# Three layers in one program: a quantised layer, an expert layer and a Haar layer, with the third expert matmul token-major

## What was changed

Three programs become one. Each engine runs twelve steps, -2 to 9, of eight slots, one for each expert; in step c it works on the experts of chunk c, on the Haar layer of chunk c-1, on the expert layer's input and routing of chunk c+1 and on the quantised layer of chunk c+2. The middle four steps are a loop of two turns. Two PSUM banks (`a`, `b`) are passed around among several uses in a fixed order. The third matmul takes the tokens as its stationary side and writes its result token-major; VectorE adds it to `xt` tile by tile with the gate as a scalar of each partition, for each expert. The relu after the second matmul moves to ScalarE.

```diff
+    E, HC, TP = Router.E, 4, CTOK // 2
+    FIRST, LOOP, LAST = -2, range(2, 6), NC + 1
+        h1, h2, y0, y1, up0, up1, a_bank, b_bank = core.banks(ctx, "l23", "h1 h2 y0 y1 up0 up1 a b".split())
+        router = Router(core, ctx, "l3c", kept=True)
+        a = Turns(a_bank, a_freed, [("out", 1), ("turn", 1), ("score", 1), ("turnq", 2)], FIRST, LOOP)
+        b = Turns(b_bank, b_freed, [("sums", -1), ("down", -1), ("change", -1)], FIRST, LOOP)
...
             # GpSimd
+                        if e == 0 and has(c, -1):
+                            norm_f.rstd_of(pool, c - 1, 1 - k)
+                        if e == 2 and has(c, 1):
+                            norm_x.rstd_of(pool, c + 1, 1 - k)
+                        if e == 3 and has(c, 2):
+                            norm_q.rstd_of(pool, c + 2, k)
+                        if e == 6 and has(c, 2):
+                            finish(c + 2, k)
...
             # VectorE
-                        nc.vector.scalar_tensor_tensor(hidden2[:, e % 2, :], h2[:], 0.0, weight_bc[:, e % 2, :], ALU.max,
-                                                       ALU.mult).then_inc(hidden2_ready, 1)
+                def add_experts(c, k, e):
+                    n = E * c + e
+                    ve.wait_ge(y_ready, n + 1)
+                    if e == 0:
+                        ve.wait_ge(router.parts_done, c + 1)
+                    else:
+                        ve.wait_ge(added, CT * n)
+                    for i in range(CT):
+                        tile = core.xt[:, c * CT + i, :]
+                        nc.vector.scalar_tensor_tensor(tile, y_bank[e % 2][:, i * P:(i + 1) * P], router.combine[:, k, i, e:e + 1],
+                                                       tile, ALU.mult, ALU.add).then_inc(added, 1)
...
+                        if has(c):
+                            add_experts(c, k, e)
+                        if e == 0 and has(c, -2):
+                            add_change(c - 2)
+                        if e == 0 and has(c, -1):
+                            moments_f(c - 1, 1 - k)
+                        if e == 1 and has(c, 1):
+                            add_q(c + 1)
+                        if e == 1 and has(c, -1):
+                            normalise_f(c - 1, 1 - k)
+                            add_input(c - 1, 1 - k)
+                        if e == 2 and has(c, 1):
+                            moments_x(c + 1, 1 - k)
+                        if e == 3 and has(c, 1):
+                            normalise_x(c + 1, 1 - k)
+                        if e == 3 and has(c, 2):
+                            moments_q(c + 2, k)
+                        if e == 4 and has(c, 2):
+                            normalise_q(c + 2, k)
+                        if e == 5 and has(c, 2):
+                            quantise_x(c + 2, k)
+                        if e == 6 and has(c, 1):
+                            router.route(ve, c + 1, 1 - k, logits, logits_ready, [0, 1])
+                        if e == 7 and has(c, 1):
+                            router.route(ve, c + 1, 1 - k, logits, logits_ready, [2])
...
             # ScalarE
+                def relu2(c, e):
+                    act.wait_ge(h2_ready, E * c + e + 1)
+                    nc.scalar.activation(hidden2[:, e % 2, :], h2[:], ACT.Relu).then_inc(hidden2_ready, 1)
...
+                        if e + 2 < E and has(c):
+                            relu1(c, e + 2)
+                        if e + 2 >= E and has(c, 1):
+                            relu1(c + 1, e + 2 - E)
+                        if e + 1 < E and has(c):
+                            relu2(c, e + 1)
+                        if e + 1 == E and has(c, 1):
+                            relu2(c + 1, 0)
+                        if e == 2 and has(c, -1):
...
+                            columns_f(c - 1, 1 - k)
+                        if e in (3, 4) and has(c, -1):
+                            gelu(c - 1, 1 - k, e - 3)
+                        if e == 4 and has(c, 1):
+                            columns_x(c + 1, 1 - k)
+                        if e == 6 and has(c, -1):
+                            copy_change(c - 1, 1 - k)
+                        if e == 6 and has(c, 1):
                             router.exponentials(act, c + 1)
+                        if e == 7 and has(c, 2):
+                            columns_q(c + 2, k)
...
             # TensorE
-                    nc.tensor.matmul(spread[:], w["const_select"][:, e, :], weight_t[:, k, :], start=True, stop=True
-                                     ).then_inc(spread_ready, 1)
...
-                    mm = nc.tensor.matmul(y_bank[k][:], w["l3c_w3"][:, e, :], hidden2[:, e % 2, :],
-                                          start=(e == 0), stop=(e == E - 1))
+                    wait_reuse(pe, added, CT * (E * c + e - 1))
+                    for i in range(CT):
+                        mm = nc.tensor.matmul(y_bank[e % 2][:, i * P:(i + 1) * P], hidden2[:, e % 2, i * P:(i + 1) * P],
+                                              w["l3c_w3"][:, e, :], start=True, stop=True)
+                    mm.then_inc(y_ready, 1)
...
                     for e in range(E):
+                        if e + 2 < E and has(c):
                             layer1(c, k, e + 2)
+                        if e + 2 >= E and has(c, 1):
                             layer1(c + 1, 1 - k, e + 2 - E)
+                        if has(c):
+                            layer3(c, e)
+                        if e + 1 < E and has(c):
+                            layer2(c, e + 1)
+                        if e + 1 == E and has(c, 1):
+                            layer2(c + 1, 0)
+                        if e == 0 and has(c, 1):
...
+                            out_q(c + 1, 1 - k)
+                        if e == 2 and has(c, -1):
+                            add_pairs(c - 1, 1 - k)
+                        if e in (3, 4) and has(c, -1):
+                            up(c - 1, 1 - k, e - 3)
+                        if e == 4 and has(c, 1):
                             turn_x(c + 1, 1 - k)
+                        if e == 5 and has(c, 1):
                             score(c + 1, 1 - k)
+                        if e in (5, 6) and has(c, -1):
+                            down(c - 1, 1 - k, e - 5)
+                        if e == 7 and has(c, -1):
+                            turn_change(c - 1, 1 - k)
+                        if e == 7 and has(c, 2):
+                            turn_q(c + 2, k)
...
-LAYERS = [layer0_conv, layer01, layer1_ffn, layer2_conv, layer2_ffn, layer3_conv, layer3_ffn]
+LAYERS = [layer0_conv, layer01, layer1_ffn, layer2_conv, layer23]
```

More of the change, by code:

```diff
@@ L1556, in _, with __init__, exact, count @@
                 fuse(GROUPS - 1, 1)
-def layer2_ffn(core):
+class Turns:
+    def __init__(self, bank, freed, uses, first, loop):
+        self.bank, self.freed, self.uses, self.first, self.loop = bank, freed, uses, first, loop
+    def exact(self, name, step):
+        total = 0
+        for s in range(self.first, step + 1):
+            for n, ahead in self.uses:
+                total += 0 <= s + ahead < NC
+                if s == step and n == name:
+                    return total
+        raise ValueError(name)
+    def count(self, name, chunk):
+        ahead = dict(self.uses)[name]
+        if isinstance(chunk, int):
+            return self.exact(name, chunk - ahead)
+        at = [self.exact(name, s) for s in self.loop]
+        each = at[1] - at[0]
+        assert at == [at[0] + each * n for n in range(len(at))]
+        return each * chunk + at[0] - each * (self.loop[0] + ahead)
+    def have(self, eng, name, chunk):
+        eng.wait_ge(self.freed, self.count(name, chunk))
+    def free(self, eng, name, chunk):
+        wait_reuse(eng, self.freed, self.count(name, chunk) - 1)
+def layer23(core):
     nc, w = core.nc, core.w
+    E, HC, TP = Router.E, 4, CTOK // 2
+    FIRST, LOOP, LAST = -2, range(2, 6), NC + 1
     LARGEST, SMALLEST, EXPONENT = 448.0, 2.0 ** -6, 0x7F800000
     ROUND = 1.5 * 2.0 ** 20
+    fc1, fc1_b, fc2, fc2_b = (w[f"l3f_{n}"] for n in ("fc1", "fc1_b", "fc2", "fc2_b"))
     with ExitStack() as ctx:
-        xn = core.sbuf(ctx, "l2f_xn", [P, 2, CT, C])
+        qxn = core.sbuf(ctx, "l2f_xn", [P, 2, CT, C])
         power = core.sbuf(ctx, "l2f_power", [P, 2, CT * C])
@@ L1577, in layer2_ffn @@
         bias16 = core.sbuf(ctx, "l2f_bias16", [P, C], BF16)
[L1578 to L1582, removed]
-        with nc.Block() as block:
+        xn = core.sbuf(ctx, "l3c_xn", [P, 2, CT, C])
@@ new lines, in layer23 @@
+        xc = core.sbuf(ctx, "l3c_xc", [P, 2, CTOK])
+        hidden1 = core.sbuf(ctx, "l3c_hidden1", [P, 2, CTOK])
+        hidden2 = core.sbuf(ctx, "l3c_hidden2", [P, 2, CTOK])
+        fxn = core.sbuf(ctx, "l3f_xn", [P, 2, CT, C])
+        pair_sum = core.sbuf(ctx, "l3f_pair_sum", [P, 2, TP])
+        hidden = core.sbuf(ctx, "l3f_hidden", [P, 2, HC, TP])
```

(179 more changed lines are left out.)

169 lines of the change are left out of this document (87 added, 82 removed).

## The program it belongs to

```python
t = t + _L2_ffn_ref(_ln_t(t), ...)   # qdq to fp8-e4m3 values, one 128x128 matmul, bias
x = x + _L3_conv_ref(_ln_c(x), ...)  # 8 experts of three 128x128 matmuls, top 2 of a softmax
t = t + _L3_ffn_ref(_ln_t(t), ...)   # Haar transform, 128 -> 512 gelu -> 64 on its low part

# _L3_conv_ref
probs = softmax(tokens @ gate_w); rw, sel = top_k(probs, 2); rw = rw / rw.sum(-1)
combine = (one_hot(sel, e) * rw[..., None]).sum(axis=1)
h1 = relu(einsum('td,edh->eth', tokens, w1))
h2 = relu(einsum('eth,ehg->etg', h1, w2))
y = einsum('etg,egf->etf', h2, w3)
out = einsum('etf,te->tf', y, combine)
```

## Where the time went without the edit

| | |
|---|---|
| profiled execution, device time | 1420.69 us |
| its span in the profile | 1418.9 us |
| TensorE matmuls busy | 1067.2 us (75%) |
| VectorE busy | 1007.9 us (71%) |
| ScalarE busy | 621.9 us (44%) |
| GpSimd busy | 520.2 us (37%) |
| quantised layer, expert layer, Haar layer | from 1046.5, 1121 and 1358 us to the end at 1418.9 us |
| relu times gate on VectorE (L1755), 64 of them | 44.3 us, 692 ns each |

### One profiled run, no edit

One profiled execution on the slowest core, in us unless ns is written; L12 is line 12 of the kernel. 1 busy time (PEld: TensorE's weight loads), 2 busy tenths in 40 slices (PEclk: granted clock), 3 DMA queues, 4 the chain that ended last, 5 costly groups with the idle time before them and its releaser, 6 DMA issues. The chain is left out here.

```text
span 1418.9 us, 16405 instructions
## 1 busy us (share of the span) xinstructions
PE 1067.2 (75%) x4090; PEld 570.8 (40%) x4090; DVE 1007.9 (71%) x2302; ACT 621.9 (44%) x995; POOL 520.2 (37%) x433
## 2 busy tenths in 40 slices
PE   5598887787888787888858553687851299999978
PEld 4365433433434343444322121475630134434357
DVE  5443889989998999899896787457789634434345
ACT  0136574565565655754745532241520133444434
POOL 1102455646655556556564564114015300000011
PEclk9799998899878988988955555795885599999989
DMA  5000788779777778687886996200000000000001
GB/s 176 4 1 0 195 206 200 179 170 220 185 174 186 179 188 203 167 203 192 203 212 160 218 240 154 82 0 1 1 0 0 0 0 1 1 0 0 0 8 52
DMA packets 50752, 154.71 MB, mean 109 GB/s; under 512 B 10370, under 2 KB 12260, under 8 KB 50428
## 3 DMA queue, kind: packets, MB, share of 16 engines
q1 hardware_dynamic: 45904, 149.84, 43.7%
q10 hardware_dynamic: 4780, 4.13, 0.9%
HBM read 143.46 MB, written 10.49 MB: 108 GB/s over the span
## 5 line engine op out<-in xcount | busy, mean ns | idle before, releaser
L589 POOL TENSOR_TENSOR l1c_read<-l1c_state,l1c_c 128x512 f32<-128x512 f32 x256 | 328.4, 1285 | 317.3 <-DVE l1c_state L721 310.8
L721 DVE TENSOR_TENSOR_SCAN l1c_state<-l_dec_bank,l1c_inflow 128x512 f32<-128x512 f32 x256 | 310.9, 1215 | 37.1 <-ACT l_dec_bank L857 36.9
L857 ACT ACTIVATE l_dec_bank<-l1c_lanes,l1c_a_neg 128x510 f32<-128x510 f32 x256 | 173.8, 686 | 145.9 <-DMA l1c_lanes<-scratch 75.7
L1051 PE MATMUL l_fy_bank<-w_l0f_w,l0f_hidden 128*128 128x128 f32 x1024 | 160.0, 305 | 60.4 <-DVE xt L739 60.0
L1051 PEld LDWEIGHTS l_fy_bank<-w_l0f_w,l0f_hidden 128*128 128x128 f32 x1024 | 141.0, 211 | 144.6 <-issue 78.6
L714 DVE TENSOR_TENSOR l1c_inflow<-l1c_lanes,l_b_bank 128x512 f32<-128x512 f32 x256 | 172.5, 674 | 24.9 <-DMA l1c_lanes<-scratch 19.3
L1043 PE MATMUL l_h_bank<-l0f_xc,w_l0f_w 128*128 128x512 f32 x256 | 159.6, 710 | 8.1 <-ACT l0f_hidden L875 8.0
L875 ACT ACTIVATE l0f_hidden<-l_h_bank,w_l0f_b 128x512 f32<-128x512 f32 x128 | 87.4, 683 | 115.8 <-PE l_h_bank L1043 115.2
L1755 DVE SCALAR_TENSOR_TENSOR l3c_hidden<-l3c_h_bank,l3c_weight_bc 128x512 f32<-128x512 f32 x64 | 44.3, 692 | 124.9 <-PE l3c_h_bank L1869 124.9
L739 DVE SCALAR_TENSOR_TENSOR xt<-l_fy_bank,l0f_combine,xt 128x128 f32<-128x128 f32 (+1 forms) x256 | 75.9, 337 | 57.7 <-PE l_fy_bank L1051 57.5
L980 PE MATMUL l_y_bank<-l1c_read,l1c_fold 128*32 128x512 f32 x512 | 88.5, 771 | 31.9 <-POOL l1c_read L589 31.9
(11 more groups left out here) (276 smaller groups left out, 1810.3 us busy)
## 6 DMA issues: line engine op xcount, KB each, us to landing
l1c_lanes<-scratch SPq DMA_DIRECT2D x256, 512.0 KB, 6.2
scratch<-l1c_delta SPq DMA_DIRECT2D x16, 512.0 KB, 3.1
xt<-in_x SPq DMA_DIRECT2D x8, 256.0 KB, 5.6
w_l0f_w<-in_l0f_w ACTq DMA_DIRECT2D x2, 1024.0 KB
out<-xt SPq DMA_DIRECT2D x8, 256.0 KB, 2.0
w_l3c_w<-in_l3c_w SPq DMA_DIRECT2D x3, 512.0 KB, 4.5
w_l1f_fc<-in_l1f_fc ACTq DMA_DIRECT2D x2, 256.0 KB, 2.8
w_l2c_fuse<-in_l2c_fuse SPq DMA_DIRECT2D x2, 256.0 KB, 2.8
```

The costliest lines, as they stand in the source:

```text
L589: nc.gpsimd.tensor_tensor(read[:, u % READS, :], state[:, u % STATES, :], c_all[:, group(u) % 2, :], ALU.mult).then_inc(read_done, 1)
L721: nc.vector.tensor_tensor_scan(state[:, u % STATES, :], dec_bank[u % 2][:], inflow[:, u % DEEP, :], 0.0, ALU.mult, ALU.add).then_inc(state ...
L857: nc.scalar.activation(images(dec_bank[u % 2][:]), images(lanes[:, u % RING, 0, :]), ACT.Exp, scale=a_neg[:, j:j + 1]).then_inc(decay_read ...
L1051: mm = nc.tensor.matmul(fy_bank[:, i * P:(i + 1) * P], hidden[:, (FT * e + f) % 4, i * P:(i + 1) * P], w["l0f_w2"][:, e, f, :], start=(f = ...
```

## Forecast, written ahead of the run

TensorE was to bound the full steps: 25 + 27 + 6 x 31 + 27 + 16 = 281 us against 372.5 for the three layers, some 90 us less, giving 1329 us, range 1313 to 1354.

## Timing with the edit

Faster: a run takes 7.7% less time than it did.

The kernel takes 1310.01 us (median of four runs, 1308.42 to 1314.12) against 1420.16 us before: ratio 0.923, 95% interval 0.9198 to 0.9262. The profiled execution took 1308.42 us, its span is 1306.6 us.

What follows compares the result with a forecast made beforehand.

Steps and rivals of the forecast that it cites:

- TensorE should set the pace: In the full steps of the merged layers, TensorE bounds the time, with VectorE close behind.
- VectorE's 28 us: Merged layers: VectorE's busy time a chunk, from 192.74 us less 44 for the weighted relu plus 256 short adds.
- a full step is thus about 31 us: Merged step on TensorE: experts 22.8 us, Haar matmuls 6.0, quantised layer's about 1, transposes and scores 1.5.
- Fill, first and last chunk, drain: Outside full steps: 25 us until the first expert, 26 to 28 for each end chunk, 16 after the last expert.
- Engines waiting at each handover: Rival, merged steps: in-order engines wait at shared-bank handovers, GpSimd slows VectorE's copies; 1424 us; slower by over 1%: 0.02.
- the 43 us a step: Merged step length in the handover rival, at which the kernel would take 1424 us.

## Afterwards

### Why the prediction was right in direction and missed in size

The forecast was 1329 us, in a range from 1313 to 1354; the kernel takes 1310 us, faster by more than the range allowed.

**The main cause of the gain.** Three layers that ran one after the other in 372.0 us now take 266.3 us, because the work that had no use for TensorE runs beneath the expert layer's matmuls. The largest part is the quantised layer: for 74 us TensorE was busy for 10 and VectorE for 62. With that layer alone taken out of the merged program the stretch grew by 55.5 us; inside, it lengthens a step by 0.7 us. The Haar layer was mostly matmuls already (48 of 61 us busy): with it alone taken out the stretch grew by only 11.0 us. The other 39 us (105.7 - 55.5 - 11.0, if the parts add up) belong to the token-major third matmul together with the new order of slots. In the old order, with the layers apart, that matmul brought 10.4 us. With the same matmul in the new order a chunk's experts take about 23.6 us (24.3 with the Haar layer apart, less 0.7 for the quantised layer) against 27.2 in the old order, so by this estimate the order gives the other 29 us in eight chunks. The merged program with the old third matmul was not run, so what the new order is worth without the token-major matmul stays open.

**"TensorE should set the pace", with VectorE close behind.** The first half holds, the second doesn't. In four full steps TensorE is busy for 113.67 of 114.86 us. An extra tile of 0.23 us for each expert lengthened the step by 1.4 of 1.8 us; half of VectorE's adds, 4.1 us a step, left out shortened it by 0.6 us. Both differ from the plain rule by the same wait of TensorE, about half a microsecond a step on average, for the Haar layer's normalised chunk. VectorE's 28 us were too many: it is busy for 23.4. The splitting of the gates went with the old matmul, and the quantised layer's normalising instructions, of which 24 took a mean of 1056 ns beside GpSimd before, take 342 ns now, since GpSimd's rounding falls beside the routing instead.

**The step that failed: "a full step is thus about 31 us".** It is 28.5 (171.19/6), and over six steps that is 15 us, about the whole miss of the stretch (281 forecast, 266.3 measured). The terms had been read from stretches that held waits or a lower clock. The largest is the experts: 22.8 us forecast, 20.9 by starts (8 x 2.61). A long matmul was taken at 0.93 us, a third of an expert's turn of 2.78 us; but in that turn only the third matmul (L1874) takes 0.86 us to the next start, the other two 0.96, as these two rows of the kernel before show between the start of the first matmul at 1212.32 and that of the next matmul that spreads the gates at 1215.10:

```profile
1213.28 1.02 PE L1874 MATMUL l3c_y_bank<-l3c_hidden,w_l3c_w 128*128 128x512 f32 x2
1214.14 1.02 PE L1869 MATMUL l3c_h_bank<-l3c_hidden,w_l3c_w 128*128 128x512 f32 x2
```

In the filled step 0.86 is the rule. The trace puts one of the two 0.1 us down to VectorE's relu, which the third matmul's weight load waits for, and names nothing for the other. The short matmuls were taken at 0.99 us; they take 0.89 when their input is there. The Haar layer was taken at 6.0 us, its busy time by eight, at a granted clock of 0.92; inside a step its matmuls add up to 5.3 us from start to start, and it costs 4.5, as they also fill waits that stand open without them (the step without the Haar layer is 24.3 us, of which TensorE is busy for 23.65). The quantised layer was taken at about 1 us, from a stretch at half clock; it costs 0.7. The transposes and scores, taken at 1.5, are 1.25.

**Fill, first and last chunk, drain.** The first chunk (24.0 us) and the last (22.5) were over-priced at 27, 7.5 us together. The fill was under-priced, 28.4 against 25, and the drain, 20.2 against 16. In the fill, four instructions that quantise the small weight matrix run beside GpSimd's rounding, and three of them take about 1.2 us, as these rows of VectorE's timeline show:

```profile
1046.51 1.25 DVE L1717 TENSOR_SCALAR l2f_kernel_v<-l2f_kernel_v,l2f_inverse 128x128 f32<-128x128 f32 x1
1047.79 1.30 DVE L1719 TENSOR_SCALAR l2f_kernel_v<-l2f_kernel_v 128x128 f32<-128x128 f32 x1
1049.13 1.08 DVE L1721 TENSOR_SCALAR l2f_kernel_power<-l2f_kernel_v 128x128 uint32<-128x128 uint32 x1
1050.24 0.23 DVE L1724 TENSOR_SCALAR l2f_kernel_power<-l2f_kernel_power 128x128 f32<-128x128 f32 x1
```

Before the change they ran ahead of GpSimd's work, in 0.23 to 0.29 us each. Behind them the quantised layer's first matmul (L1916) waits 2.2 us for VectorE, which then also copies the Haar layer's weights (1.43 us with the Haar layer apart, without that copy); with the quantised layer as a program of its own it waits 0.69 us, for ScalarE's copy. So about 1.5 of the 3.4 us by which the fill was under-priced lie here, and the rest stays open:

```profile
1051.88 0.58 PE L1916 MATMUL l_a_bank<-l2f_kernel_q,l2f_qc 128*128 128x128 bf16 x4 [2.20 <-DVE l3f_w_up L1739]
```

In the drain TensorE waits 5.9 us for the last chunk's normalisation and comes back at the lower of its two clock levels, 1.2 GHz (granted clock 0.50 from 1293.0 to 1299.0 us): in the timeline, the eight matmuls that take two times 0.86 us in a step take 3.6 from start to start.

```profile
1293.00 1.97 PE L1958 MATMUL l_b_bank<-w_const_pair_sum,l3f_xn 128*128 128x64 f32 x8 [5.93 <-DVE l3f_xn L133]
1295.44 3.78 PE L1966 MATMUL l_up_bank<-l3f_pair_sum,l3f_w_up 128*128 128x256 f32 x8 [0.47 <-ACT l3f_pair_sum L1858]
1299.01 1.06 PE L1973 MATMUL l_b_bank<-l3f_pair_sum,w_const_minus_low 128*128 128x256 f32 x2
```

**What is left of the miss.** The terms add up to 14.7 us less than forecast. Another 6.6 us lie in the part ahead of the three layers, which the change doesn't touch: it took 1046.9 us in the profile of before, whose 1420.69 us less 91.5 are the forecast, and 1040.3 in the profile after, among eight profiles from 1040.28 to 1052.19. The range reached 16 us below the forecast: either of the two would have stayed inside, both together did not. The second is luck: the same changed kernel run a second time took 1315.9 us in the median (1308.4 to 1324.1), which lies inside the range, with the same stretch of 266.3 us in its profile.

**Engines waiting at each handover**, the way to the other side at 1424 us, didn't come in the merged program: TensorE idles for 1.2 us in four full steps of 114.86. With the token-major matmul put alone into the separate layers it did, and there it ate most of the gain: TensorE waits 1.5 us for VectorE's normalising and 1.2 us for ScalarE's copy in each chunk, and the chunk stays at 27.2 us against 27.5 before. The 1424 us don't follow from the 43 us a step: six such steps put into the prediction's sum give 353 us, near 1401.

### What to carry to other kernels

Price merging by what the merged layer leaves idle on the engine that will set the step: the quantised layer with TensorE busy for 10 of 74 us paid 55 us, the Haar layer with 48 of 61 paid 11. Build the step from starts to starts of instructions that waited for nothing; here busy time and the period of a chain both held waits or a low clock that the filled step doesn't have. A shorter lane on the busiest engine can be worth little until the chain that feeds the next chunk has time again: the same matmul that fits a merged step of 28.7 us gained 0.2 us a chunk in the old order.

### What the runs showed of the hardware

Some of VectorE's instructions on SBUF stretch beside GpSimd's two-input instructions. Over the merged program the 128x256 comparison of the router (L313) has a mean of 916 ns (417 to 1392) and the 128x32 subtraction (L316) one of 415; in the separate expert layer, where GpSimd was nearly idle, they took 416 and 192. It is not every instruction each time: L316's median stays at 192 ns, its longest is 1140; and at 1065.71 us another 128x256 operation of the router (L319) took its usual 0.41 us while GpSimd's add beside it (L1687) took 1.44 against 1.15 at 1048.97. The lines of VectorE in the merged program:

```profile
L313 DVE TENSOR_TENSOR l3c_beats<-l3c_logits 128x256 f32<-128x256 f32 x8 | 7.3, 916 | 0.0
...
L316 DVE TENSOR_TENSOR l3c_shifted<-l3c_logits,l3c_top 128x32 f32<-128x32 f32 x8 | 3.3, 415 | 0.3
```

The Trainium skill, "SBUF — State Buffer", section "Who interferes with whom", puts this down to a port pair that the two engines share and that one holds for a whole instruction; the rows agree so far as a stretched instruction (1.25 us) is about as long as GpSimd's own (1.26 us, L1681). Here it can cost little in the steps: VectorE has 5 us of slack in each, and TensorE waits for it about half a microsecond.

Changing between two functions of ScalarE was cheap. The merged program alternates Gelu and Exp and loads a table 14 times, 1283 ns each; between the copy ahead and the load, and between the load and the Exp, ScalarE's timeline shows 10 ns each:

```profile
1145.92 0.69 ACT L1868 ACTIVATE l3f_change<-l_b_bank,l3f_half_b 128x512 f32<-128x512 f32 x1 [0.27 <-PE l_b_bank L1976]
1146.62 1.28 ACT L287 ACT_TABLE_LOAD   x1
1147.91 0.23 ACT L287 ACTIVATE l3c_expd<-l3c_shifted 128x32 f32<-128x32 f32 x1
```

The Trainium skill, "ScalarE: Activation LUTs", section "What ACT_TABLE_LOAD costs", gives the same 1283 ns and some 1380 ns of draining on top, 2.66 us for a switch. No such gap stands in this trace, and the measurement decides: 1.3 us.
